# Row statistics by sevens between the sort's phases, weight folds between phases, and two key column ranges exchanged and turned separately from phase 11 on

### What does this kernel compute?

```python
agg = jax.ops.segment_sum(x[edge_col], edge_row, num_segments=N_NODES)
h = agg + (1.0 + EPS) * x
h = h @ W1 + b1
out = h @ W2 + b2
...
xn = _layernorm(x, axis=-1)
x = x + _L0_gnn_ref(xn, src, dst, ...) + _L0_mix_ref(xn[None], ...)[0]
x = x + _L0_ffn_ref(_layernorm(x, axis=-1)[None], ...)[0]
```

### What was edited?

1. The 49 row statistics are made by sevens: a seven after row phase 7 and one after each of the next six halves of a phase (columns, rows, columns, ...); the norms come after the columns of phase 11.
2. Two of the eleven weight folds stay ahead of the first turn; three each come after the row turns of phases 8, 9 and 10.
3. From the rows of phase 11 on, key columns 0 to 511 and 512 to 895 are exchanged as two chains, the second three steps behind the first, and each is turned and landed for itself. The first column step of phase 17 crosses the two and stays whole.
4. The 49 tables start at phase 11 instead of 8: four after each row hand-over of phases 11 to 16, three to five at each column hand-over of phases 12 to 17, a third of them (one) between the two turns.

```diff
 
-            after_cols = {11: 1, 12: 1, 13: 2, 14: 2, 15: 2, 16: 3, 17: 2}
-            after_rows = {k: 4 for k in range(8, 17)}
+            TABLES_FROM = 11
+            after_cols = {12: 3, 13: 4, 14: 4, 15: 4, 16: 5, 17: 5}
+            after_rows = {k: 4 for k in range(TABLES_FROM, 17)}
+            APART, LAG = 11, 3
             assert sum(after_cols.values()) + sum(after_rows.values()) == NT
 
+
+            def folds_in(k):
+                return range(2 + 3 * (k - 8), 5 + 3 * (k - 8)) if k <= 10 else ()
 
             PER_SOFT = 6
...
+                def in_rows(a, s, flip=False, lo=0, hi=WIDTH):
+                    halves = lambda buf: buf[:, lo:hi].rearrange("p (m t s) -> p m t s", t=2, s=s)
                     x, y = halves(key[a]), halves(key[1 - a])
                     upper = lambda half: half[:, :, 1, ::-1] if flip else half[:, :, 1, :]
                     exchange(x[:, :, 0, :], upper(x), y[:, :, 0, :], upper(y))
-                    ch.settle()
-
-                def in_cols(a, s):
+
+                def in_cols(a, s, lo=0, hi=WIDTH):
                     x, y = key[a], key[1 - a]
-                    whole = WIDTH // (2 * s) * (2 * s)
-                    if whole:
-                        halves = lambda buf: buf[:, 0:whole].rearrange("p (m t s) -> p m t s", t=2, s=s)
+                    whole = lo + (hi - lo) // (2 * s) * (2 * s)
+                    if whole > lo:
+                        halves = lambda buf: buf[:, lo:whole].rearrange("p (m t s) -> p m t s", t=2, s=s)
                         exchange(halves(x)[:, :, 0, :], halves(x)[:, :, 1, :], halves(y)[:, :, 0, :], halves(y)[:, :, 1, :])
-                    met = max(WIDTH - whole - s, 0)
+                    met = max(hi - whole - s, 0)
                     if met:
                         lower, upper = slice(whole, whole + met), slice(whole + s, whole + s + met)
                         exchange(x[:, lower], x[:, upper], y[:, lower], y[:, upper])
-                    alone = slice(whole + met, min(whole + s, WIDTH))
+                    alone = slice(whole + met, min(whole + s, hi))
                     if alone.start < alone.stop:
                         ch.tick(v.tensor_copy(y[:, alone], x[:, alone]))
+
+                def apart(step, n, landed, seen, done):
+
+
+                    ends = [ch.k, ch.k]
+                    for i in range(n + LAG):
+                        for half, j in ((0, i), (1, i - LAG)):
+                            if 0 <= j < n:
+                                if j == 0:
+                                    v.wait_ge(landed, seen + half + 1)
+                                ch.settle(running=ch.k - ends[half])
+                                step(j, *HALF_BANKS[half])
+                                ends[half] = ch.k
+                                if j == n - 1:
+                                    ch.settle()
+                                    v.sem_inc(done, 1)
+
+                def row_stats(g):
+                    v.wait_ge(x_in, 16 * NG)
+                    for t in range(7):
+                        ch.tick(v.bn_stats(stats[:, 7 * g + t, :], acc[:, 7 * g + t, :]))
+
+                def row_norms():
                     ch.settle()
+                    mean_var(v, link, stats, stat_mean[:], var[:], stat_a[:])
+                    link(v.tensor_scalar(stat_a[:], var[:], LN_EPS, None, ALU.add))
+                    rsqrt(v, link, rstd[:], stat_a[:], stat_b[:])
+                    link(v.tensor_tensor(stat_a[:], rstd[:], rstd[:], ALU.mult))
+                    link(v.tensor_tensor(stat_a[:], stat_a[:], var[:], ALU.mult))
+                    link(v.tensor_scalar(stat_a[:], stat_a[:], LN_EPS, None, ALU.add))
+                    rsqrt(v, link, rz[:], stat_a[:], stat_b[:])
+                    link(v.scalar_tensor_tensor(stat_a[:], stat_mean[:], -1.0, rstd[:], ALU.mult, ALU.mult))
+                    v.sem_inc(stats_ready, 1)
+
+                def between(n):
+                    if n < NG:
+                        row_stats(n)
+                    elif n == NG:
+                        row_norms()
 
                 a = 0
                 for k in range(1, ROW_PHASES + 1):
                     for n in range(k):
                         in_rows(a, 1 << (k - 1 - n), flip=n == 0 and k > 1)
+                        ch.settle()
                         a = 1 - a
-                v.sem_inc(rows_done, 1)
-
-                v.wait_ge(x_in, 16 * NG)
-                for g in range(NG):
-                    for t in range(7):
-                        ch.tick(v.bn_stats(stats[:, 7 * g + t, :], acc[:, 7 * g + t, :]))
-                ch.settle()
-                mean_var(v, link, stats, stat_mean[:], var[:], stat_a[:])
-                link(v.tensor_scalar(stat_a[:], var[:], LN_EPS, None, ALU.add))
-                rsqrt(v, link, rstd[:], stat_a[:], stat_b[:])
-                link(v.tensor_tensor(stat_a[:], rstd[:], rstd[:], ALU.mult))
-                link(v.tensor_tensor(stat_a[:], stat_a[:], var[:], ALU.mult))
-                link(v.tensor_scalar(stat_a[:], stat_a[:], LN_EPS, None, ALU.add))
-                rsqrt(v, link, rz[:], stat_a[:], stat_b[:])
-                link(v.scalar_tensor_tensor(stat_a[:], stat_mean[:], -1.0, rstd[:], ALU.mult, ALU.mult))
-                v.sem_inc(stats_ready, 1)
+                v.sem_inc(rows_done, 2)
+                between(0)
 
                 for k in range(ROW_PHASES + 1, PHASES + 1):
                     _, a, _, b = homes[k]
-                    v.wait_ge(cols_in, 2 * (k - ROW_PHASES))
-                    for n in range(k - ROW_PHASES):
-                        in_cols(a, 1 << (k - ROW_PHASES - 1 - n))
-                        a = 1 - a
-                    v.sem_inc(cols_done, 1)
-                    v.wait_ge(rows_in, 2 * (k - ROW_PHASES))
-                    for n in range(ROW_PHASES):
-                        in_rows(b, 1 << (ROW_PHASES - 1 - n))
-                        b = 1 - b
-                    v.sem_inc(rows_done if k < PHASES else sorted_, 1)
+                    m = k - ROW_PHASES
+                    by_col = lambda j, lo, hi: in_cols((a + j) % 2, 1 << (m - 1 - j), lo, hi)
+                    by_row = lambda j, lo, hi: in_rows((b + j) % 2, 1 << (ROW_PHASES - 1 - j), False, lo, hi)
+                    if k <= APART:
+                        v.wait_ge(cols_in, 2 * m)
+                        for j in range(m):
+                            by_col(j, 0, WIDTH)
+                            ch.settle()
+                        v.sem_inc(cols_done, 2)
+                        between(2 * m - 1)
+                    elif k < PHASES:
+                        apart(by_col, m, cols_in, 2 * (m - 1), cols_done)
+                    else:
+                        v.wait_ge(cols_in, 2 * m)
+                        by_col(0, 0, WIDTH)
+                        apart(lambda j, lo, hi: by_col(j + 1, lo, hi), m - 1, cols_in, 2 * (m - 1), cols_done)
+                    if k < APART:
+                        v.wait_ge(rows_in, 2 * m)
+                        for j in range(ROW_PHASES):
+                            by_row(j, 0, WIDTH)
+                            ch.settle()
+                        v.sem_inc(rows_done, 2)
+                        between(2 * m)
+                    else:
+                        apart(by_row, ROW_PHASES, rows_in, 2 * (m - 1), rows_done if k < PHASES else sorted_)
```

ScalarE's order (TensorE's is the same, with turns in place of landings):

```diff
@@ -936,20 +989,36 @@
                     a.activation(tile_of(n), bank[5 + n % 2][:, 0:C], ACT.Copy).then_inc(g_ready, 1)
 
                 step = 0
+                for n in range(KC):
+                    folded(n)
                 for k in range(ROW_PHASES + 1, PHASES + 1):
-                    land(k - ROW_PHASES - 1, cols_mm, key[homes[k][1]], cols_in)
-                    if k == ROW_PHASES + 1:
+                    here = after_cols.get(k, 0)
+                    land(k - ROW_PHASES - 1, 0, cols_mm, key[homes[k][1]], cols_in)
+                    for _ in range(here // 3):
+                        table(step)
+                        step += 1
+                    land(k - ROW_PHASES - 1, 1, cols_mm, key[homes[k][1]], cols_in)
+                    for _ in range(here - here // 3):
+                        table(step)
+                        step += 1
+                    here = after_rows.get(k, 0)
+                    land(k - ROW_PHASES - 1, 0, rows_mm, key[homes[k][3]], rows_in)
+                    if k == TABLES_FROM:
+                        land(k - ROW_PHASES - 1, 1, rows_mm, key[homes[k][3]], rows_in)
                         a.wait_ge(stats_ready, 1)
                         normed(0)
                         normed(1)
                         turned(0)
-                    for _ in range(after_cols.get(k, 0)):
+                    for _ in range(here // 3):
                         table(step)
                         step += 1
-                    land(k - ROW_PHASES - 1, rows_mm, key[homes[k][3]], rows_in)
```

(167 more changed lines are left out.)

### What did one profiled run look like?

How to read it: one execution, slowest core, us unless ns; L and a number is a source line. 1 busy time by engine, 2 the same in 40 slices (tenths; PEclk the granted TensorE clock), 3 DMA queues, 4 the chain that set the end, 5 groups by cost and what they waited for, 6 DMA issues and landing times. The chain is left out here.

```text
span 2365.7 us, 37306 instructions
## 1 busy us (share of the span) xinstructions
PE 1949.0 (82%) x11060; PEld 1696.2 (72%) x11060; DVE 1712.8 (72%) x3400; ACT 770.9 (33%) x1591; POOL 1340.0 (57%) x1134
## 2 busy tenths in 40 slices
PE   4665377777766589999999999976799999999997
PEld 2554244544545478777787877875799999999997
DVE  9677656666667666666666666639799999999995
ACT  1443111111101011111111111241466666666664
POOL 0000177777777557777777777200456665656563
PEclk9677689899988799999999999858899999999998
DMA  6232255555556434444444444314488888888883
GB/s 193 85 111 95 67 151 163 166 159 162 170 181 210 150 100 140 128 128 127 130 128 126 128 129 131 120 68 138 142 233 232 232 232 234 231 233 228 234 225 83
DMA packets 247615, 374.04 MB, mean 158 GB/s; under 512 B 36968, under 2 KB 188141, under 8 KB 247502
## 3 DMA queue, kind: packets, MB, share of 16 engines
q1 hardware_dynamic: 178644, 222.95, 29.5%
q0 software_dynamic: 64096, 145.69, 23.7%
q10 hardware_dynamic: 4762, 4.06, 0.5%
HBM read 305.54 MB, written 67.05 MB: 157 GB/s over the span
## 5 line engine op out<-in xcount | busy, mean ns | idle before, releaser
L483 POOL DMA_INDIRECT b_arena<-gt_d,b_idx x880 | 899.8, 1023 | 313.2 <-issue 258.1
L712 DVE TENSOR_TENSOR g_acc<-g_acc,b_bank 128x256 f32 x880 | 367.2, 417 | 374.7 <-PE b_bank L1160 321.3
L1160 PE MATMUL b_bank<-b_arena,b_hot 128*128 128x256 f32 x1760 | 475.6, 401 | 160.1 <-DMA b_arena<-gt_d,b_idx 92.9
L1160 PEld LDWEIGHTS b_bank<-b_arena,b_hot 128*128 128x128 f32 x1760 | 338.5, 199 | 263.9 <-DMA b_arena<-gt_d,b_idx 112.1
L1663 POOL DMA_INDIRECT out<-b_yw,r_slot_row x112 | 216.9, 1937 | 216.7 <-DVE b_yw L1789 194.0
L1697 PE MATMUL b_bank<-b_part 128*128 128x256 f32 x2688 | 333.9, 284 | 3.7 <-DVE b_part L1793 3.7
L1697 PEld LDWEIGHTS b_bank<-b_part 128*128 128x128 f32 x2688 | 328.6, 193 | 4.0 <-issue 4.0
L1750 ACT ACTIVATE b_hT<-b_bank,w_vec 128x256 f32<-128x256 f32 x448 | 224.3, 501 | 205.7 <-PE b_bank L1697 203.5
L1711 PE MATMUL b_bank<-b_w_hi,b_part 128*128 128x256 f32 x896 | 257.9, 288 | 0.0
L1711 PE MATMUL b_bank<-b_w_lo,b_part 128*128 128x256 f32 x896 | 253.3, 283 | 0.0
L1711 PE MATMUL b_bank<-b_w_hi,b_h_lo 128*128 128x256 f32 x896 | 253.2, 283 | 0.0
(11 more groups left out here) (294 smaller groups left out, 2768.5 us busy)
## 6 DMA issues: line engine op xcount, KB each, us to landing
w_E<-in_ffn_W SPq DMA_DIRECT2D x112, 1024.0 KB, 7.3
b_arena<-gt_d,b_idx POOLq DMA_INDIRECT x880, 2.8
kx_d<-b_groups SPq DMA_DIRECT2D x49, 256.0 KB, 3.5
b_groups<-kx_d SPq DMA_DIRECT2D x7, 1792.0 KB, 9.9
w_b2e<-in_ffn_b SPq DMA_DIRECT2D x56, 128.0 KB, 3.4
g_acc<-in_x SPq DMA_DIRECT2D x7, 896.0 KB, 16.3
xn_d<-b_groups SPq DMA_DIRECT2D x49, 128.0 KB, 1.8
xT_d<-b_groups SPq DMA_DIRECT2D x49, 128.0 KB, 1.8
```

Source lines behind the costliest of these rows:

```text
L483: pool.indirect_dma_start(out=rows[:, i % RING], out_offset=None, in_=gt_d, in_offset=bass.IndirectOffsetOnAxis(ap=idx_s[:, i:i + 1], axis ...
L712: v.tensor_tensor(tile, tile, item_bank(i), ALU.add).then_inc(added, 1)
L1160: pe.matmul(item_bank(i), hot[:, i // UNIT % 2, i % UNIT], rows[:, i % RING], start=True, stop=True).then_inc(summed, 1)
```

### How long did it take before?

| what | value |
|---|---|
| median of the runs (lowest to highest) | 2375.6 us (2370.31 to 2379.01) |
| profiled execution, its span | 2367.53 us, 2365.7 us |
| end of row phase 7 / start of phase 8 / end of the sort on VectorE | 42.65 / 67.20 / 268.17 us |
| first gather of the 880 issued | 292.89 us |
| 880 gathers on GpSimd | 899.8 us busy, 1023 ns each |
| row statistics, 49 BATCH_NORM_STATS2 | 16.11 us |
| 100 to 250 us: TensorE granted clock | 0.76 |
| 49 tables on ScalarE, 64 to 262 us | 28.9 + 18.8 + 18.2 = 65.9 us, 1.34 us a table |

### What did the forecast say?

VectorE was taken to bound the sort from 42.65 to 268.17 us. Statistics 16 to 19 us plus key halves 10 to 13 net made 26 to 32 us less; 27 was taken, giving 2348 us, range 2338 to 2361.

### Did it help?

The kernel now needs 1.3% less time.

The changed kernel takes 2339.38 us (median, 2335.31 to 2347.48), the kernel before 2374.33 us in four runs (2370.31 to 2379.01; the table ahead has 2375.6). The ratio is 0.9868, 95% interval 0.9835 to 0.9900: about 31 us less, between 24 and 39; the two medians lie 35 us apart. The two profiled executions differ by 26.7 us (spans of 2365.7 and 2339.0 us), and 25.2 us of that arise before the sort is done: on VectorE it ends at 243.00 us instead of 268.17 us.

What follows compares the result with a forecast made beforehand.

Steps and rivals of the forecast that it cites:

- the key ranges: Sort from phase 11's rows: exchanging and turning keys as two halves was to save 10 to 13 us net.
- tables might delay landings: Hand-overs from phase 12: four or five tables in each may delay some landings, so 27 us was taken.
- a shorter sort shifts all the rest: After the sort: everything later waits for the sorted keys, so a shorter sort shifts the rest; gathers only start earlier.
- nineteen hand-overs cost VectorE 55.5 us: Sort, second group's window: VectorE's idling at nineteen hand-overs, 44.6 + 7.0 + 3.9 = 55.5 us, about 2.9 us each.
- other figures, 2.4 and 3.3 us: Sort hand-overs: row ones were to fall from 2.4 to about 0.3 us, column ones from about 3.3 to 1.3.
- the statistics fit into the gaps by sevens: Hand-overs: sevens of 2.3 us fit gaps of 2.4 to 3.3 us; this part was to save 16 to 19 us.
- the norms cover a gap: Norms on VectorE: they keep about 8.4 us, but cover one gap.
- moving the folds doesn't touch VectorE: Phases 8 to 10: the matrix products placed between these phases don't touch VectorE; no size given.
- the second range's last steps cover the first one's turn: Hand-overs with two halves: the second half's last three steps, about 2.0 us, cover the first's turn, saving 22 to 25.
- a group of seven steps grows by 0.9 us: Sort with two halves: each seven-step group grows by about 0.9 us, 13 groups by 11 to 12 us.
- An interleaved step: Exchange in two halves: 0.35 + 0.35 for 512 keys and 0.28 + 0.28 for 384, interleaved about 1.24 us.
- packed tables might hold back the second turn: Each of 13 late hand-overs costs 3 us more; with the statistics gain 2388 us; slower was given 0.01.

### Why was the prediction right, and which terms were off?

The main cause, as measured: VectorE sets the pace from 42.5 us until the sort is done, and the change takes 25.2 us of its idle time and of its exposed statistics away (sort's end at 243.0 instead of 268.2 us); what follows keeps its length to 1.5 us. Of the 25.2 us, 14.4 come from exchanging and turning 512 and 384 key columns apart, and 10.8 from the statistics between the phases, with the folds and tables moved out of their way.

The direction was right, and the mechanism in the main. That the total came near is in part luck: the statistics gave 10.8 us where 16 to 19 were forecast, the key ranges 14.4 where 10 to 13 were. Their sum, 25.2 us, lies just under the forecast sum of 26 to 32, and near the 27 that was taken because tables might delay landings, which they did not.

- That a shorter sort shifts all the rest: right. From the sort's end to the kernel's end it took 2097.5 us before and 2096.0 us after. The forecast of 27 us less (2348 us) stands against 26.7 us between the profiled executions, 31 us (24 to 39) by the ratio, and 35 us between the medians. The measured 2339.38 us lies near the lower end of the range (2338 to 2361). What the four runs gained beyond the profiled pair is not explained; single runs differ by more than that.
- That nineteen hand-overs cost VectorE 55.5 us: a misreading. Of that idle time 52.0 us (41.2 + 6.9 + 3.9) end with a landing, and the gaps between the groups of steps add up to 51.9 us, 2.7 each and not 2.9. The sums went by other figures, 2.4 and 3.3 us, and these hold.
- That the statistics fit into the gaps by sevens: right in mechanism, mis-sized at 16 to 19 us; the stretch gave 10.8 us. Three things were left out. The first turn to columns used to hide behind the statistics and now stands open, 2.56 us. The three column gaps of phases 9 to 11 grew from 8.8 to 13.35 us, 4.6 us: TensorE was granted 0.50 of its clock there, where in the kernel before it had 0.67 to 0.81 around the same turns, and phase 10's turn stood behind a fold. With all folds ahead of the first turn and the rest as changed the three gaps were 4.03 us each, 12.1 in sum: so 3.3 us are the clock's and 1.3 the fold's; with the statistics put back in one piece they stayed at 13.1 us, so the statistics don't cause them. A last, small one: the norms cover a gap that was 1.8 us, not 2.4.
- Why the clock was lower there stays open. The tables were moved out of phases 8 to 10, and two of the three turns start after 3.8 and 4.9 us without work on TensorE. But no run put the tables alone back, and with the two key ranges alone on the kernel before, its tables in their old place, two of the three gaps were 4.02 us as well, the turns starting 5.45 us after TensorE's last work.
- That moving the folds doesn't touch VectorE: right where they now stand, apart from the 1.3 us at phase 10. But the forecast gave the move no part in the gain. With all folds ahead of the first turn and the rest as changed, VectorE waited 18.8 us for that turn and the sort ended 17.7 us later.
- That the second range's last steps cover the first one's turn: right, and more fully than forecast. The twelve hand-overs of the second stretch, from the rows of phase 11 to the sort's end, fell from 34.0 to 4.05 us, 30 us instead of 22 to 25. Four steps of the second range follow the end of the first, not three, so 2.7 us are covered and not 2.0, and a column gap fell to 0.22 us where 1.3 was forecast.
- That a group of seven steps grows by 0.9 us: mis-sized; it grew by 1.19 us (8.34 to 9.53), and the 13 groups by 15.6 us, not 11 to 12. An interleaved step came near the forecast (1.21 us measured, 1.24 forecast, though its four terms add up to 1.26). The rest is the fourth step alone at the end and a full settling of 0.2 us when the first range is handed over. The two errors on this part nearly cancel: net 14.4 us, against 10 to 13.
- That packed tables might hold back the second turn: didn't happen. At the first column hand-over with two ranges the second one is landed 1.35 us after VectorE starts on the first, and needed 3.06 us after it; at no hand-over does the trace show an exchange of the second range idle for its landing. The 2388 us given for that case don't come out of its terms either: from 2375.6 us, 39 us more (13 times 3) and the statistics' 16 to 19 less is 2396 to 2399 us.
- A rival for the second stretch, that it got faster because TensorE's clock is granted more (0.84 against 0.76) with the tables packed, is ruled out: with the key ranges put back together and the tables still packed (0.81) it took 145.8 us, against 146.3 before and 131.9 with the change. The ranges alone, on the kernel before, brought it to 132.5 us.

### What carries over to other kernels?

When one engine goes through a chain of steps and hands over to others in between, split the data in two and let one half lag: its last steps hide the other half's hand-over. Price both sides from the trace: here two halves cost 15.6 us more in instructions and settling and saved 30 us of gaps. Work put into gaps only counts for the gaps that were open; look what hid behind it in its old place, and at which granted clock the engine that has to answer runs in them: here three of these gaps grew by 3.3 us with it. And look at the order of the engine that has to answer: spreading the statistics on VectorE was worth nothing until nine of the eleven folds had left TensorE's queue ahead of the first turn.

### What did the runs show of the hardware?

- The same hand-over takes longer or shorter by TensorE's granted clock: with whole keys, 4.02 us at 0.50 (1.2 GHz) and 2.50 us at 1.00 (2.4 GHz), and lengths between where the clock changed under way (2.72 us before, at 0.81 on average). In the changed kernel the fourteen matmuls of a turn took 1.80 us 1.8 us after the first folds, and 3.35 us after 4.9 us without work. The Trainium skill, "TensorE: Matmul & The Clock Gate", section "What's actually happening", has 1.2 GHz as the idle state and activity as what lifts it. These two turns agree; phase 10's turn to columns does not fit so simply, as it stood straight behind 11 us of fold matmuls, the last of them one column wide, and took 3.33 us at 0.50.
- VectorE's exchange has a fixed part: 625, 421 and 355 ns for 448, 256 and 192 elements. The Trainium skill, "VectorE: DVE Perf Modes", section "The TRN2 errata — SBUF-src ops pay a fixed extra latency per instruction", gives (N + 151) / 0.96 ns for an fp32 tensor_tensor addition; for the minimum here it makes, as an estimate from that page, 624, 424 and 357 ns, and the rows agree within 1%. Without dependence the next one starts 0.54 us after a 448-wide one and 0.34 us after a 256-wide one; behind one that it depends on, 0.65 and 0.45 us. Interleaving two chains recovers this 0.10 us at each step.
- What follows the sort, the same instructions in every kernel, took 2095.1 to 2106.4 us in six profiles. From the first gathered sum on VectorE to the last took 1198.5 to 1207.8 us, and from there to the experts' first matmul 173.5 to 177.9 us; the experts' matmuls took 664.7 to 665.1 us each time. So single runs differ by more than 10 us for reasons outside the sort, and the sort's end tells small changes apart where the whole time doesn't. What moves the gathers is not explained here. In the kernel before the 880 gathers start between 292.9 and 1494.2 us: 1200 us is how long they take, and not when they end.
